# Cross-attention: q and k evicted once as fp32, their halves made on GpSimd, row transfers issued from two queues

## The edit

ScalarE copies q and each chunk of k once from the PSUM bank to fp32 tiles in SBUF (`cqt`, `ckt`) and frees the bank. GpSimd writes the hi half from that tile and subtracts for the lo half. SyncE issues the 48 q transfers and the k transfers of the second half of the heads (slots 2 and 3), GpSimd the 24 k transfers of the first half (slots 0 and 1). VectorE's two subtractions go. A wait of TensorE for `rows_init` at the start goes too; the queues that issue row transfers wait for it.

```diff
--- before.py
+++ after.py
@@ -772,6 +772,8 @@
         ks = [sb(f"k_rows2_{s}", [P, SLOTS, LE], F32R) for s in range(2)]
         enc = sb("enc2", [P, KT, CH])
         et = sb("enct2", [P, LE + 1])
+        cq = sb("cqt", [P, L])
+        ck = sb("ckt", [P, LE])
         kh = sb("ckt_hi", [P, LE], F32R)
         kl = sb("ckt_lo", [P, LE], F32R)
         va = [sb(f"v_cross_{s}", [P, KT, NH, CHD + 1]) for s in range(2)]
@@ -783,8 +785,8 @@
         rden = sb("rden2", [P, L])
         cx = sb("ctx2", [P, L])
         m = semaphores(nc, ctx, "w2_loaded", "va_ones", "rows_init", "acc_zero", "work_ready", "bank0_free", "bank1_free",
-                       "bank2_free", "ssq_ready", "eps_added", "rstd_ready", "xs_ready", "xt_part", "qh_ready", "q_rows_lo",
-                       "q_rows_hi", "enc_loaded", "kh_ready", "ks_ready00", "ks_ready01", "ks_ready10", "ks_ready11",
+                       "bank2_free", "ssq_ready", "eps_added", "rstd_ready", "xs_ready", "xt_part", "cq_split", "qh_ready", "ql_ready", "q_rows_lo",
+                       "q_rows_hi", "enc_loaded", "ck_split", "kh_ready", "kl_ready", "k_rows_begun", "rows_begun", "ks_ready00", "ks_ready01", "ks_ready10", "ks_ready11",
                        "nm_ready", "mh_ready", "ml_ready", "st_ready", "exp_done", "pv_done", "acc_copied", "scale_begun")
         bank_free = [m.bank0_free, m.bank1_free, m.bank2_free]
         q_rows_ready = [m.q_rows_lo, m.q_rows_hi]
@@ -824,6 +826,14 @@
 
             return next(p for w, n, p in PLAN2[kind][0] if (w, n) == (what, k))
 
+        def k_rows(eng, side, s):
+            for grp in range(4):
+                h = head_of(s, grp)
+                for blk, part in enumerate((kh, kl, kh)):
+                    r = 32 * grp + CHD * blk
+                    eng.dma_start(ks[side][r:r + CHD, s, :].bitcast(F32),
+                                  part[CHD * h:CHD * h + CHD, :].bitcast(F32)).then_inc(ks_ready[side][s // 2], DMA)
+
         block = ctx.enter_context(nc.Block())
 
         @block.sync
@@ -847,8 +857,11 @@
                 load_encoder(it.i + 1)
                 if it.kind == FIRST2:
                     sp.wait_ge(m.rows_init, 5)
-                at = slot_of(it.kind, "q", 0)
-                sp.wait_ge(bank_free[at.bank], it.uses[at.bank] + (at.use + 1))
+                if it.kind[2]:
+                    at = slot_of(it.kind, "maxcol", 1)
+                    sp.wait_ge(bank_free[at.bank], it.uses[at.bank] + (at.use + 1))
+                    sp.sem_inc(m.rows_begun, 1)
+                sp.wait_ge(m.ql_ready, it.i + 2)
                 for s in range(SLOTS):
                     for grp in range(4):
                         h = head_of(s, grp)
@@ -856,17 +869,12 @@
                             r = 32 * grp + CHD * blk
                             sp.dma_start(qr[side][r:r + CHD, s, :].bitcast(F32),
                                          part[CHD * h:CHD * h + CHD, :].bitcast(F32)).then_inc(q_rows_ready[s // 2], DMA)
-                at = slot_of(it.kind, "k", NJ - 1)
-                sp.wait_ge(bank_free[at.bank], it.uses[at.bank] + (at.use + 1))
-                for s in range(SLOTS):
-                    if s == 2 and it.kind[2]:
-                        sp.wait_ge(m.st_ready, STEPS * it.i)
-                    for grp in range(4):
-                        h = head_of(s, grp)
-                        for blk, part in enumerate((kh, kl, kh)):
-                            r = 32 * grp + CHD * blk
-                            sp.dma_start(ks[side][r:r + CHD, s, :].bitcast(F32),
-                                         part[CHD * h:CHD * h + CHD, :].bitcast(F32)).then_inc(ks_ready[side][s // 2], DMA)
+                sp.wait_ge(m.kl_ready, NJ * it.i + 2 * NJ)
+                sp.sem_inc(m.rows_begun, 1)
+                if it.kind[2]:
+                    sp.wait_ge(m.st_ready, STEPS * it.i)
+                for s in range(2, SLOTS):
+                    k_rows(sp, side, s)
 
             iterations2(sp, one)
 
@@ -882,6 +890,36 @@
                         nc.gpsimd.tensor_tensor(var[:, :], ssq[:, :], g.eps[:, :], ALU.add).then_inc(m.eps_added, 1)
                         pool.wait_ge(m.eps_added, it.i + 2)
                         nc.gpsimd.tensor_tensor(rstd[:, :], var[:, :], g.minus_half[:, :], ALU.pow).then_inc(m.rstd_ready, 1)
+                    elif what == "q_lo":
+                        f = it.i + 1
+                        at = slot_of(it.kind, "q", 0)
+                        if it.kind != FIRST2:
+                            for rows_ready in q_rows_ready:
+                                pool.wait_ge(rows_ready, HALF_ROWS * f)
+                        pool.wait_ge(bank_free[at.bank], it.uses[at.bank] + (at.use + 1))
+                        pool.sem_inc(m.cq_split, 1)
+                        nc.gpsimd.tensor_copy(qh[:, :], cq[:, :]).then_inc(m.qh_ready, 1)
+                        pool.wait_ge(m.qh_ready, f + 1)
+                        nc.gpsimd.tensor_tensor(ql[:, :], cq[:, :], qh[:, :].bitcast(F32), ALU.subtract).then_inc(m.ql_ready, 1)
+                    elif what == "k_lo":
+                        f = it.i + 1
+                        at = slot_of(it.kind, "k", k)
+                        c = slice(512 * k, 512 * k + chunk_cols(k))
+                        if k == 0 and it.kind != FIRST2:
+                            for rows_ready in ks_ready[it.parity]:
+                                pool.wait_ge(rows_ready, HALF_ROWS * it.pairs + HALF_ROWS)
+                        pool.wait_ge(bank_free[at.bank], it.uses[at.bank] + (at.use + 1))
+                        pool.sem_inc(m.ck_split, 1)
+                        nc.gpsimd.tensor_copy(kh[:, c], ck[:, c]).then_inc(m.kh_ready, 1)
+                        pool.wait_ge(m.kh_ready, NJ * f + (k + 1))
+                        nc.gpsimd.tensor_tensor(kl[:, c], ck[:, c], kh[:, c].bitcast(F32), ALU.subtract).then_inc(m.kl_ready, 1)
+                        if k == NJ - 1:
+                            if it.kind == FIRST2:
+                                pool.wait_ge(m.rows_init, 5)
+                            pool.wait_ge(m.kl_ready, NJ * f + NJ)
+                            pool.sem_inc(m.k_rows_begun, 1)
+                            for s in range(2):
+                                k_rows(pool, 1 - it.parity, s)
 
             iterations2(pool, one)
 
@@ -930,9 +968,8 @@
                     elif what == "q":
                         act.wait_ge(m.work_ready, ready)
                         if it.kind != FIRST2:
-                            for rows_ready in q_rows_ready:
-                                act.wait_ge(rows_ready, HALF_ROWS * f)
-                        nc.scalar.activation(qh[:, :], src[:, 0:L], ACT.Copy).then_inc(m.qh_ready, 1)
+                            act.wait_ge(m.ql_ready, f)
+                        nc.scalar.activation(cq[:, :], src[:, 0:L], ACT.Copy).then_inc(bank_free[at.bank], 1)
                     elif what == "t":
                         act.wait_ge(m.work_ready, ready)
                         w = chunk_cols(k)
@@ -940,10 +977,9 @@
                     elif what == "k":
                         act.wait_ge(m.work_ready, ready)
                         if k == 0 and it.kind != FIRST2:
-                            for rows_ready in ks_ready[it.parity]:
-                                act.wait_ge(rows_ready, HALF_ROWS * it.pairs + HALF_ROWS)
+                            act.wait_ge(m.kl_ready, NJ * f)
                         w = chunk_cols(k)
-                        nc.scalar.activation(kh[:, 512 * k:512 * k + w], src[:, 0:w], ACT.Copy).then_inc(m.kh_ready, 1)
+                        nc.scalar.activation(ck[:, 512 * k:512 * k + w], src[:, 0:w], ACT.Copy).then_inc(bank_free[at.bank], 1)
                     elif what == "v":
                         act.wait_ge(m.work_ready, ready)
                         if k == 0 and it.kind[2]:
@@ -966,7 +1002,6 @@
             dve.wait_ge(m.rows_init, 5)
 
             def one(it):
-                f = it.i + 1
                 for what, k, at in PLAN2[it.kind][0]:
                     if at is not None:
                         src = work[:, at.bank, :]
@@ -995,17 +1030,6 @@
                         dve.wait_ge(m.work_ready, ready)
                         nc.vector.tensor_tensor(qm[:, 2 * k:2 * k + 2, :], src.rearrange("p (s n) -> p s n", s=2),
                                                 qr[side][:, 2 * k:2 * k + 2, :].bitcast(F32), ALU.add).then_inc(bank_free[at.bank], 1)
-                    elif what == "q_lo":
-                        at = slot_of(it.kind, "q", 0)
-                        dve.wait_ge(m.qh_ready, f + 1)
-                        nc.vector.tensor_tensor(ql[:, :], work[:, at.bank, 0:L], qh[:, :].bitcast(F32),
-                                                ALU.subtract).then_inc(bank_free[at.bank], 1)
-                    elif what == "k_lo":
-                        at = slot_of(it.kind, "k", k)
-                        w = chunk_cols(k)
```

(4 more changed lines are left out.)

## The program it belongs to

```python
# b=8, l=256, H=256, NH=16, CC=128, CHD=8; encoder_outputs is 1601 x 128 per batch
ci = rms_norm(hidden_states, ln_post_cross_w)
cq = heads(ci @ cq_w, NH, CHD)                  # 16 heads x 256 x 8
ckv = encoder_outputs @ ckv_w
ck, cv = jnp.split(ckv, 2, axis=-1)
ck, cv = (heads(ck, NH, CHD), heads(cv, NH, CHD))   # 16 heads x 1601 x 8
cctx = sdpa(cq, ck, cv, causal=False)           # softmax(q k^T / sqrt(8)) v
cctx = cctx.transpose(0, 2, 1, 3).reshape(b, l, CC)
hidden_states = hidden_states + cctx @ cdense_w
```

## The kernel as it stood

| | |
|---|---|
| time, three runs | 1819.65, 1805.59, 1826.65 us (median 1819.65) |
| profiled execution | time 1817.88 us, span 1816.0 us |
| granted TensorE clock, whole span | 0.832 |
| PE busy | 1510.6 us (83%) |
| PEld busy | 965.7 us (53%) |
| DVE busy | 1081.6 us (60%) |
| ACT busy | 724.9 us (40%) |
| POOL busy | 101.7 us (6%) |

### Profiler output for the unedited kernel

How to read it: one execution, slowest core, us unless ns; L and a number is a source line. 1 busy time by engine, 2 the same in 40 slices (tenths; PEclk the granted TensorE clock), 3 DMA queues, 4 the chain that set the end, 5 groups by cost and what they waited for, 6 DMA issues and landing times. The chain is left out here.

```text
span 1816.0 us, 32843 instructions
## 1 busy us (share of the span) xinstructions
PE 1510.6 (83%) x11958; PEld 965.7 (53%) x11958; DVE 1081.6 (60%) x2025; ACT 724.9 (40%) x1180; POOL 101.7 (6%) x181
## 2 busy tenths in 40 slices
PE   2788888872289999989999999999769999777876
PEld 1677777661134343434434343444359888666655
DVE  5476666642268585756866675698054443456564
ACT  0022222212017575655756565587532221133232
POOL 1111211102000000000000000000000000000000
PEclk9799999966559696866967676699789999899898
DMA  3111211101413130403122130300120000011100
GB/s 102 35 36 37 52 44 39 38 3 34 75 25 57 25 58 10 73 8 47 34 42 40 19 64 8 54 5 2 42 91 0 0 0 0 19 36 31 48 24 18
DMA packets 63679, 62.49 MB, mean 34 GB/s; under 512 B 16597, under 2 KB 56517, under 8 KB 63557
## 3 DMA queue, kind: packets, MB, share of 16 engines
q1 hardware_dynamic: 59941, 52.45, 14.2%
q0 software_dynamic: 3616, 8.39, 1.7%
HBM read 23.30 MB, written 2.10 MB: 14 GB/s over the span
## 5 line engine op out<-in xcount | busy, mean ns | idle before, releaser
L982 DVE TENSOR_REDUCE max_parts<-work 128x1 f32<-128x512 f32 x768 | 484.3, 684 | 238.8 <-PE work L1082 237.9
L917 ACT ACTIVATE probs<-st 128x1024 f32<-128x1024 f32 (+1 forms) x416 | 423.0, 1023 | 224.1 <-PE st L1098 221.4
L1116 PE MATMUL acc<-probs,v_cross 128*9 128x256 f32 (+1 forms) x3328 | 319.2, 463 | 4.1 <-ACT acc_sb L925 3.5
L1082 PE MATMUL work<-k_rows,q_rows 24*128 24x512 f32 x768 | 264.2, 584 | 64.0 <-DMA k_rows<-ckt_hi 41.8
L1098 PEld LDWEIGHTS st<-q_max_rows,k_rows 26*128 26x128 f32 (+1 forms) x1664 | 147.9, 220 | 243.3 <-issue 181.2
L1098 PE MATMUL st<-q_max_rows,k_rows 26*128 26x256 f32 (+1 forms) x1664 | 248.7, 383 | 5.1 <-issue 5.1
L1082 PEld LDWEIGHTS work<-k_rows,q_rows 24*128 24x128 f32 x768 | 114.8, 227 | 89.9 <-issue 48.5
L1389 PE MATMUL work<-xt_hi,w_gate_up_hi 128*115 128x256 f32 (+1 forms) x384 | 108.8, 283 | 15.5 <-DVE xt_lo L1310 13.2
L1116 PEld LDWEIGHTS acc<-probs,v_cross 128*9 128x9 f32 (+1 forms) x3328 | 52.8, 91 | 119.3 <-issue 72.1
L1389 PE MATMUL work<-xt_hi,w_gate_up_lo 128*115 128x256 f32 (+1 forms) x384 | 108.8, 283 | 0.0
L1389 PE MATMUL work<-xt_lo,w_gate_up_hi 128*115 128x256 f32 (+1 forms) x384 | 108.5, 283 | 0.0
(11 more groups left out here) (236 smaller groups left out, 2427.6 us busy)
## 6 DMA issues: line engine op xcount, KB each, us to landing
k_rows<-ckt_hi SPq DMA_DIRECT2D x256, 50.0 KB
k_rows<-ckt_lo SPq DMA_DIRECT2D x128, 50.0 KB
enc<-in_ctx SPq DMA_DIRECT2D x8, 768.0 KB
memory<-in_ctx SPq DMA_DIRECT2D x8, 768.0 KB
q_rows<-qkt_hi SPq DMA_DIRECT2D x128, 32.0 KB, 2.5
k_rows<-qkt_hi POOLq DMA_DIRECT2D x64, 64.0 KB, 2.4
q_rows<-cqt_hi SPq DMA_DIRECT2D x256, 8.0 KB
k_rows<-qkt_lo POOLq DMA_DIRECT2D x32, 64.0 KB, 2.6
```

What stands on the lines that cost most here:

```text
L917: nc.scalar.activation(pr[0:rows, n % 4], st[0:rows, n % 2], ACT.Exp, scale=CHD ** -0.5).then_inc(m.exp_done, 1)
L982: nc.vector.reduce_max(mp[:, half, slot, grp, t, j:j + 1], src[:, :], AX_X).then_inc(bank_free[at.bank], 1)
L1082: last = nc.tensor.matmul(dst[:, :], qr[it.parity][r, 2 * half + slot, t * P:(t + 1) * P], ks[it.parity][r, 2 * half + slot, 512 * j:512 * ...
L1116: last = nc.tensor.matmul(acc[32 * i:32 * i + CHD + 1, col, :], va[side][0:rows, kt, head_of(slot, grp), :], pr[0:rows, n % 4, i, :], star ...
```

## Forecast, written ahead of the run

The prediction took TensorE to bound the cross-attention, except at its start, where it waits for k transfers. From 1819.65 us it took off 25 us at the start and 13 us in the steady part: 1782 us, range 1763 to 1804 us.

## Timing with the edit

Faster: a run takes 6.8% less time than it did.

| | before | after |
|---|---|---|
| median | 1819.59 us (4 runs, 1805.59 to 1826.65) | 1695.03 us (4 runs, 1681.41 to 1705.9) |
| ratio, 95% interval | | 0.9322 (0.9268 to 0.9376) |
| profiled execution | 1817.88 us, span 1816.0 us | 1698.67 us, span 1696.8 us |
| granted clock, whole span | 0.832 | 0.892 |

A forecast was written before the change was run, and what follows sets the result against it.

The forecast's parts named there:

- TensorE bounds the steady part: Cross-attention, steady part: TensorE is nine tenths busy and sets the time, VectorE and ScalarE are less busy.
- the first maxima wait for k transfers standing behind the q transfers in SyncE's queue: Start of cross-attention: TensorE stands 41.8 us until the first 24 k transfers land, queued behind 48 q transfers.
- 13 of the 23 us of TensorE's waits for the k subtraction: Steady cross-attention: banks freed after ScalarE's copy alone save 13 us; part of the waits turns into waits for ScalarE.
- something that wanders and is worth ten or twenty us either way: Steady cross-attention: the granted clock wandered between 0.64 and 0.97, worth ten or twenty us either way.
- the 32 k subtractions taken from VectorE are otherwise off the path: Steady cross-attention: apart from TensorE's waits for them, removing VectorE's 32 subtractions saves no time.
- the 25 us at the start: Start of cross-attention: GpSimd issues 24 k transfers, so maxima start near 453 instead of 478.3 us; saved once, all on path.
- GpSimd's pace: Making the k halves: 1 to 2 us per 512-column chunk, about as fast as chunks arrive; k ready near 436 us.
- the way to a slower kernel: GpSimd several times slower, or VectorE's reductions slowed a tenth, costing 50 us: 1840 us; chance of slower by over 1%: 0.04.

## Review

### Why the prediction was right in its direction and wrong in its size

The main cause: ScalarE's copy frees the PSUM banks of q and k at once, so that TensorE no longer stands for about 1 us at k chunks, and its clock then stays mostly at the high level. In the steady part, from the first to the last transposed scores of the cross-attention, the mean granted clock rose from 0.78 to 0.94 and the time fell from 761.9 to 652.6 us. With the banks held again until VectorE's reductions are done (3.1 us, where it was 2.8 us before the change), and no subtraction given back to VectorE, the kernel took 1829.63 us, no less than before the change, and 20 of the 23 falls of its clock in the steady part came at the end of a wait for such a bank or right behind it.

- **That TensorE bounds the steady part, and that the first maxima wait for k transfers standing behind the q transfers in SyncE's queue.** Right. TensorE was 95% busy in the steady part before (723.69 of 761.90 us).
- **The size of the gain.** Forecast were 1782 us (1763 to 1804), a gain of 38 us. Measured were 1695.03 us, a gain of 124.6 us.
- **The step that failed: the steady part, taken as 13 of the 23 us of TensorE's waits for the k subtraction.** The steady part gave 109.3 us in the profiled executions. The prediction priced the waits by their own length and set the granted clock aside as something that wanders and is worth ten or twenty us either way. The clock went with the waits: a wait that ended at 594.8 us, of 1.03 us, was followed by a fall from 1.00 to 0.50, and 14 of the 18 falls in the steady part before stand right behind such a wait. At the lower level the matmuls take longer: three groups of unchanged matmuls were busy for 88.6 us less after the change. The waits themselves were misread, too. Of the 23 us 7.0 us lay at the start of the stage; the steady part had 16.1 us of them, and 3.6 us for the q subtraction that were left out. All 19.7 us went away, and none turned into waits for ScalarE, yet they account for less than a fifth of the 109.3 us. With extra matmuls put into the steps that end in the waits of the kernel before, it took 1795.67 us for 1820.31 us (interval of the ratio 0.9742 to 1.001), so more work cost no time; in its profiled execution, the fastest of four, the clock was 0.85 for 0.78.
- **That the 32 k subtractions taken from VectorE are otherwise off the path.** This failed too. Put back on VectorE, with the banks still freed early, the subtractions for q and k cost 37 us (1732.28 us), with no wait for a q or k bank and a clock of 0.86. By what path is not shown: most falls of the clock in that kernel came with TensorE hardly idle. With the banks held for 3.1 us the absence of the subtractions left no gain (1829.63 us). So the shares don't add up: late banks alone can use up the whole gain, the subtractions alone about a third of it. With the banks held for the old 2.8 us, but by GpSimd and not in VectorE's order, the kernel took 1771.4 us, with half of the old waits (9.2 for 19.7 us).
- **That the 25 us at the start are all on the path.** Half right. The first maxima came 22.2 us earlier, counted from the start of the stage, by just the mechanism told; the rest was lost as the chunks of k came every 3.7 us instead of every 2.4 us, at a clock of 0.50 instead of 1.00, so that the last lo half of k was there 30.9 us after the start of the stage and not after 28 us. But at the first transposed scores 14.5 us were left: TensorE now waits 19.8 us for the next batch's encoder rows instead of 6.1 us, as SyncE issues that load behind the row transfers, which the prediction did not follow up. The second queue by itself, added to the kernel before, gave 1811.15 us, no change clear of the noise (ratio 0.9974, 0.9896 to 1.0051).
- **GpSimd's pace, taken as one to two ns a column for a copy or a subtraction.** A little too low for the subtraction: a chunk of 512 columns took 0.61 us to copy and 1.26 us to subtract, 1.2 and 2.5 ns a column, 1.9 us together, within the 1 to 2 us taken for a chunk. VectorE's reductions beside it kept their mean of 684 ns, so the way to a slower kernel that the prediction named, GpSimd far slower or VectorE slowed beside it, did not open. (Its 1840 us for that way don't follow from its terms either: 50 us on top of 1782 us are 1832 us.)

### What to carry to other kernels

Where the clock row of a page is low in a stretch in which TensorE looks nine tenths busy, the short waits there can cost far more than their length: here 20 us of waits went with 109 us. Look for who frees the bank, and in whose order that instruction stands; a copy to SBUF that frees the bank at once is worth its extra work on an engine with room. And when a transfer is moved up, look at what stands behind it in the same queue: it is the next wait.

### What the runs showed of the hardware that was not expected

- The clock of TensorE fell behind waits of about 1 us, with the engine at work on both sides of them (14 of 18 falls before the change), but not behind every one: seven waits of about 1.1 us in the steady part after the change were followed by no fall. With the subtractions back on VectorE it fell six times with TensorE hardly idle before. In the kernel after the change the fall near 727 us came at a pause of 3.0 us at the turn of the loop, and it stayed at 0.50 until past 740 us although TensorE was 100% busy.
- The time of one kernel follows its clock from run to run: of 13 runs of the kernel before on one chip the one at 0.846 took 1793.62 us and the one at 0.813 took 1845.59 us, 52 us for 0.033. By that rate, as an estimate, the 0.060 between the profiled executions before and after are 94 of their 119 us.
- When VectorE counted up a semaphore with an instruction of its own and without a wait, GpSimd went on at 568.5 us, about 1 us before the two reductions that stand ahead of the count in VectorE's order had ended.
- GpSimd issued 8-row transfers at 0.50 us each (22 in the 10.9 us from 442.67 to 453.56 us), SyncE alone at 0.67 us. While both issued, SyncE's took 1.5 us each (8 from 443.15 to 455.3 us).
